# Two exponentials on ScalarE issued behind a scaling and a weight split instead of ahead of them

**Trace summary.** How to read it: one execution, slowest core, us unless ns; L and a number is a source line. 1 busy time by engine, 2 the same in 40 slices (tenths; PEclk the granted TensorE clock), 3 DMA queues, 4 the chain that set the end, 5 groups by cost and what they waited for, 6 DMA issues and landing times. The chain is left out here.

```text
span 1576.8 us, 32373 instructions
## 1 busy us (share of the span) xinstructions
PE 1551.4 (98%) x12991; PEld 1268.9 (80%) x12991; DVE 1049.9 (67%) x1689; ACT 850.4 (54%) x1420; POOL 783.4 (50%) x747
## 2 busy tenths in 40 slices
PE   8999999999999999999999999999999999999997
PEld 6778888888888888888877888888888888888686
DVE  5877766665666756576877656667665656666566
ACT  4654556555555555555464555556555554545542
POOL 3565554546364554545354463644545463643506
PEclk9999999999999999999999999999999999999999
DMA  5110201111120201111012111102011111103212
GB/s 201 54 49 20 63 27 55 41 41 55 35 61 8 61 28 55 41 41 54 1 55 95 41 54 35 55 10 66 28 55 41 41 54 35 43 20 91 86 42 107
DMA packets 49524, 80.54 MB, mean 51 GB/s; under 512 B 4896, under 2 KB 13600, under 8 KB 49376
## 3 DMA queue, kind: packets, MB, share of 16 engines
q1 hardware_dynamic: 49376, 78.48, 15.9%
HBM read 70.07 MB, written 8.39 MB: 50 GB/s over the span
## 5 line engine op out<-in xcount | busy, mean ns | idle before, releaser
L434 PE MATMUL PS<-xh,wh 128*128 128x512 f32 x1280 | 519.9, 406 | 0.6 <-DVE xl L954 0.6
L434 PE MATMUL PS<-xh,wl 128*128 128x512 f32 x1280 | 500.8, 391 | 0.0
L434 PE MATMUL PS<-xl,wh 128*128 128x512 f32 x1280 | 499.1, 390 | 0.0
L1023 DVE SCALAR_TENSOR_TENSOR cb<-PS,P,cb 128x496 f32<-128x496 f32 (+2 forms) x576 | 412.6, 716 | 126.4 <-ACT cb L755 112.8
L1318 POOL TENSOR_TENSOR wl<-rw,wh 128x512 fp32r<-128x512 f32 x160 | 207.9, 1305 | 185.7 <-ACT wh L706 185.6
L1338 POOL TENSOR_TENSOR ysum<-yq 128x256 f32<-128x256 f32 x128 | 109.5, 856 | 356.2 <-ACT yq L802 356.1
L434 PEld LDWEIGHTS PS<-xh,wl 128*128 128x128 f32 x1280 | 240.5, 188 | 53.0
L434 PEld LDWEIGHTS PS<-xh,wh 128*128 128x128 f32 x1280 | 240.9, 188 | 50.3 <-issue 1.0
L434 PEld LDWEIGHTS PS<-xl,wh 128*128 128x128 f32 x1280 | 241.4, 189 | 44.6
L755 ACT ACTIVATE cb<-PS,P 128x512 f32<-128x512 f32 x192 | 148.5, 773 | 198.1 <-PE PS L434 198.1
L547 PE MATMUL PS<-oh,yh 128*128 128x512 f32 x512 | 200.1, 391 | 1.3 <-POOL yl L1347 0.8
(11 more groups left out here) (195 smaller groups left out, 2142.6 us busy)
## 6 DMA issues: line engine op xcount, KB each, us to landing
rw<-in_w_in SPq DMA_DIRECT2D x160, 256.0 KB, 2.7
ro<-in_w_out SPq DMA_DIRECT2D x64, 256.0 KB, 2.9
x2s<-acc SPq DMA_DIRECT2D x16, 256.0 KB, 3.0
out_x<-acc SPq DMA_DIRECT2D x16, 256.0 KB, 2.6
acc<-in_x SPq DMA_DIRECT2D x3, 1024.0 KB, 9.3
wh<-x2s SPq DMA_DIRECT2D x8, 256.0 KB, 3.8
wl<-x2s SPq DMA_DIRECT2D x8, 256.0 KB, 4.5
acc<-in_x SPq DMA_DIRECT2D x4, 256.0 KB, 4.6
```

Of the source, the lines that this page charges most:

```text
L434: mm = e.matmul(PS[:, proj_bank(n, m), :], w[:, m, 128 * k:128 * k + 128], v[:, k, a:a + 512], start=(i == 0), stop=(i == 11))
L1023: e.scalar_tensor_tensor(out=cv[:, :, d:32], in0=pv[:, :, 0:32 - d], scalar=P[:, P_CW + 4 * c + 3 - d:P_CW + 4 * c + 4 - d], in1=cv[:, :, ...
```

**Old kernel.**

| | before |
|---|---|
| median of 3 runs | 1578.07 us (1577.86 to 1578.78) |
| profiled execution, time | 1578.78 us |
| its span | 1576.8 us |
| TensorE matmul busy | 1551.4 us, 98% |
| VectorE busy | 1049.9 us, 67% |
| ScalarE busy | 850.4 us, 54% |
| GpSimd busy | 783.4 us, 50% |

**Reference program.**

```python
proj = jnp.einsum('bld,pd->blp', hidden_states, in_proj_w)
gate = proj[..., :I]; hbc = proj[..., I:I + CONV_DIM]; dt = proj[..., -H:]
...
xBC = jax.nn.silu(conv)                      # conv over K = 4 steps of hbc
dt_p = jax.nn.softplus(dt + dt_bias)
A = -jnp.exp(A_log)
dA = jnp.exp(dt_p * A)
dtx = dt_p[..., None] * x
def step(state, inp):
    dA_t, dtx_t, B_t, C_t = inp
    state = state * dA_t[..., None, None] + dtx_t[..., None] * B_t[:, :, None, :]
    y_t = jnp.einsum('bhpn,bhn->bhp', state, C_t)
    return (state, y_t)
y = jnp.moveaxis(ys, 0, 1) + x * D[None, None, :, None]
yn = (yg * lax.rsqrt(var + EPS)).reshape(B, L, I) * norm_weight
yn = yn * jax.nn.silu(gate)
out = jnp.einsum('bli,di->bld', yn, out_proj_w)
```

**Patch.** In steps m = 8 of each stage the call `expo(n)` on ScalarE moves from directly behind the eviction of projection 8 to the end of the step. It then stands behind `scale_x(n, 3)` and behind `split_o_hi` (even stages) or `split_w_hi` (odd stages but the last). No instruction is added or removed, and no wait is changed.

```diff
@@ -833,8 +833,6 @@
                         silu(n, m - 1)
                     if n and m == 3:
                         y_high(n - 1, 3)
-                    if m == 8:
-                        expo(n)
                     if m == 6:
                         scale_x(n, 0)
                         scale_x(n, 1)
@@ -846,6 +844,8 @@
                         split_w_hi(n // 2 + 1, m)
                     if b is not None and 2 <= m <= 5:
                         mixed_hi(4 * b + m - 2)
+                    if m == 8:
+                        expo(n)
```

**Forecast.** TensorE was taken to bound the kernel, busy throughout from 160 to 700 us, so delays count in full. 28 stages x 0.45 us, 12.6 us, on 1578.1 gave a forecast of 1590.5 us, range 1582 to 1597.

**Effect.** Run time went up by 0.75%.

The changed kernel takes 1590.18 us (1589.69 to 1590.87), the kernel before 1578.42 us in the runs beside it: 11.8 us longer, ratio 1.0075, 95% interval 1.0061 to 1.0087. It is slower, by 0.75%. The clock granted to TensorE was 0.996 of full speed (the level of 2.4 GHz) after and 0.997 before, so the clock is not what differs.

What follows compares the result with a forecast made beforehand.

Steps and rivals of the forecast that it cites:

- That nothing could be gained: ScalarE before the exponentials: no idle time the two moved operations could fill; earlier work on another engine wins nothing.
- That nothing else is delayed: ScalarE's eviction of projection 9: comes no later, since the same work stands ahead of it.
- The shift of Lt: Exponentials on ScalarE, behind one scaling and one weight split: Lt comes 1.2 to 1.35 us later.
- The stall of one stage: TensorE behind projection 9: second turn about 0.25 us late, second Y product 0.4 to 0.5 us late, no slack behind.
- The number of stages: 28 stages stall at 0.45 us each, 12.6 us; stages 0, 15, 16 and the last should escape.
- The time: Whole kernel: 1590.5 us, range 1582 to 1597; chance of slower 0.87.
- The other side: TensorE's true slack is 1.3 us or more: time stays at 1578 or gains to 1577.5; same 0.10, faster 0.03.

**Why the prediction was right.**

**Main cause.** TensorE's stream was full, and the change makes it stand idle once in each of 26 of 32 stages. ScalarE issues the exponentials behind a scaling and a weight split, so their result Lt comes 1.22 us later in even stages and 1.12 us in odd ones. TensorE's second Y product, which needs Lt by way of the mask products on VectorE, had 0.74 us to spare. The rest, 0.48 and 0.38 us, is lost: 14 x 0.482 + 12 x 0.376 = 11.3 us of the 11.8 us measured. Three runs show it from three sides. With the exponentials behind the scaling alone (0.61 us late) the kernel took 1578.56 us, no more than before. With a third operation ahead of them, another 0.61 us, it took 1607.96 us, and each of the 26 stages lost 0.61 to 0.63 us more. And with two more matmuls (0.454 us) ahead of the turn, the changed kernel and the kernel before took the same, 1592.37 and 1591.93 us.

**That nothing could be gained.** The prediction said that the exponentials had no wait in front of them that the two moved operations could fill, and that earlier weights win nothing while TensorE is full. Both held: the exponentials' table load stood right behind the eviction, and the only stages where TensorE's decay sums were themselves late (1 and 17) show no gain either, but the same distance as before.

**That nothing else is delayed.** The prediction said that the eviction of projection 9 would come no later, since the same work stands ahead of it. It comes 5.53 us behind the eviction of projection 8 in both traces. This is why the loss is only the wait at the turn and the Y products and isn't passed on to the next projection.

**The shift of Lt.** Foreseen was that Lt, the result of the exponentials, comes 1.2 to 1.35 us later; it was 1.22 us in even stages and 1.12 us in odd ones, whose shorter split was not reckoned with. The starts of the operations in their old place held a further 0.12 us which the new order saves: the scaling starts 0.50 us behind the start of the eviction, and the table load had started 0.62 us behind it.

**The stall of one stage.** Foreseen was that TensorE starts the second turn of x, which reads the first half of Lt, about 0.25 us late and the second Y product 0.4 to 0.5 us late. The turn was 0.355 us late in even stages and 0.25 us in odd ones. It was set too low in even stages, since the turn starts 0.145 us behind the end of the exponential it waits for, and the prediction put nothing there. The second Y product started 0.43 us late in even stages and 0.33 us in odd ones, and was 0.48 and 0.38 us late from its fifth matmul on. The two delays do not add: the second is the larger and contains the first. With the mask product cut short, so that the Y product need not wait for it, the kernel took 1585.54 us, 7.8 us over the kernel before, which is the turn's part (14 x 0.355 + 12 x 0.25 = 8.0 us); the mask product adds the other 0.127 us in each of the 26 stages: 0.078 us ahead of the Y product's first matmul and 0.049 us behind its fourth. With the first exponential back in its place and only the second one late, both of these waits were gone and a third showed, the first Y product's for the second half of Lt: 1582.68 us.

**The number of stages.** This step missed by a little: 28 stages were foreseen, 26 stall. Stages 0, 15 and 16 escape, as was said, by the dt product's 12 matmuls, and the last since it moves no split (its shift is 0.61 us). But stages 1 and 17 escape too. There TensorE's decay sums wait for the decays that GpSimd writes until 111.77 + 1.91 = 113.68, here in stage 1 after the change (the view names no releaser):

```profile
111.77 1.91 POOL L1329 TENSOR_TENSOR yl<-al,C 128x1024 fp32r<-128x1024 f32 x1
```

```profile
113.78 0.47 PE L453 MATMUL PS<-yh,uf 128*128 128x512 f32 x1 [1.05 <-issue]
```

That wait stands behind projection 8 and ahead of projection 9, so TensorE comes later to all behind it, while ScalarE starts from projection 8. The wait could have been read from the trace of the kernel before, where it is 1.06 us. But the escape is narrow: in stage 1 the second Y product started 1.41 us behind the end of the second mask product before the change and 0.20 us after it, of which 0.11 us are no slack (0.053 us up to the start of its weights' load and 0.056 us from there to the matmul, by the single records). What keeps it so small is the first mask product, which is longer in these two stages. In stage 1, before and after:

```profile
116.45 1.43 DVE L1053 TENSOR_TENSOR big<-Lt,gmt 128x512 f32<-128x512 f32 x1 [4.21 <-ACT Lt L794]
```

```profile
116.42 1.54 DVE L1053 TENSOR_TENSOR big<-Lt,gmt 128x512 f32<-128x512 f32 x1 [5.33 <-ACT Lt L794]
```

It takes 0.69 us in stage 8, one of the stages that stall. That stages 1 and 17 lose nothing could not have been told from the wait of 1.06 us alone.

Two stages more at a slightly larger stall (0.45 for a mean of 0.433 us) is how 12.6 us were forecast for the 11.3 us that the stages lose.

**The time.** That the forecast of 1590.5 us lies within 0.3 us of the measured 1590.18 us is in part luck. The sum of the prediction gives 1578.1 + 12.6 = 1590.7 us; its 12.6 us are 1.3 us more than the stages lose, and what makes up for most of that is about 0.5 us of loss that is not located and the kernel before, which took 0.35 us more beside the changed one than in the runs that the prediction had (1578.42 against 1578.07 us).

**The other side.** The prediction named as the way to no loss at all that TensorE's modelled starts are early and its true slack is 1.3 us or more. It is 0.74 us: with 0.61 us of delay no stage lost anything, and with 1.12 us each of the odd ones lost 0.38 us.

**What to carry to other kernels.**

Where one engine is full, ask of each result that others make for it how long before its use it is ready; an instruction may be put ahead of its producer for free only up to that slack, and past it every stage pays the rest. Follow the result to its last reader on the full engine, through the engines between (here the second mask product, not Lt itself), and count only the largest of the waits in one stage. The idle time that such a shift makes can be filled by work that the full engine has to do anyway, put in front of the reader: two more matmuls a stage there cost about 2 us in the changed kernel (1592.37 against 1590.18 us) and 14 us in the kernel before (1591.93 against 1577.79 us).

**What the runs showed of the hardware.**

- The view of waits holds only part of a stall. It gives 6.2 us at the turn, the single records 11.3 us: it counts from the modelled end of the last matmul, and it has no line for the second Y product. In the window from 160 to 700 us busy time fell by 2.8 us, where the 12 stages in it lost 6 x 0.482 + 6 x 0.376 = 5.1 us. The Trainium skill ("Perfetto Trace Analysis", at its beginning) calls matmul busy time a bad metric for how close a kernel is to roofline, because matmuls are pipelined. The traces agree that it is one to distrust: with the same matmuls, the busy time of the whole run rose from 1551.4 to 1557.8 us. Starts are what to compare.
- A switch of ScalarE's table cost 1.29 us here: eviction's end at 427.60, load at 427.62, exponential at 428.91. The Trainium skill ("ScalarE: Activation LUTs", section "What ACT_TABLE_LOAD costs") gives 1283 ns for the load, as the trace has it, and another 1380 ns of drain for each switch, which this trace does not show; the measurement decides.
- On ScalarE the operation behind a scaling (128x512, with a factor for each partition) started 0.61 us behind the scaling's start, and the one behind the plain copy of the odd stages' split 0.51 us behind the copy's. That is the 0.1 us between even and odd stages all through this study.
- A mask product on VectorE takes 0.69 us, but 35 of the 128 in the kernel before took 1.2 to 1.8 us. Each of these ran into an elementwise instruction of GpSimd and ended 0.55 us behind the end of one. No run here tests the cause.
